# Six half-block inserts per key block in place of four, with VectorE's order rearranged

### What is the reference?

```python
mod = (_silu(c) @ wmod).reshape(1, 6, 1, -1)
sa, ca, ga, sb, cb, gb = (mod[:, i] for i in range(6))
ga, gb = (sign(g) * maximum(abs(g), 0.25) for g in (ga, gb))
h = _layernorm(x) * (1 + ca) + sa            # x: 1 x 2048 x 128
x = x + ga * attention(h)
h = _layernorm(x) * (1 + cb) + sb
x = x + gb * ffn(h)                          # hidden 384, weights int32 / 127

def attention(x):                            # 16 heads of 8
    v = log_map(mu, project(x))              # clip, square sum, root, arccosh, scale
    q, k, vv = (split_heads(v @ W.T) for W in (Wq, Wk, Wv))
    g = metric(x)                            # two tanh layers, scales q
    sc = einsum("bhqd,bhkd->bhqk", q * g, k) / sqrt(8)
    out = merge_heads(einsum("bhqk,bhkd->bhqd", softmax(sc), vv)) @ Wo.T
    return project(project(mu) + out * 0.1)
```

### What was edited?

Each later block now takes six inserts at six pairs in a row (3 to 8, 11 to 16, 19 to 24): two halves of the transposes, two of the keys, two of the values. Copies, splits and loads of the keys go by halves too, and scores and products wait for the half that they need. VectorE's program is put in the order of the inserts: the next block's centring stands behind the first half of the transposes, its normalising and clipping behind the second, its squares between the two halves of the values, the rest behind them. The three logarithms on ScalarE stand at steps 4, 21 and 37 instead of 5, 19 and 35. The other lines of the diff rename and index.

```diff
-TRANSPOSE_AT = {3: 1, 11: 2, 19: 3}
-KEYS_AT = {4: 1, 12: 2, 20: 3}
-VALUES_AT = {6: (1, 0), 7: (1, 1), 14: (2, 0), 15: (2, 1), 22: (3, 0), 23: (3, 1)}
-LOG_AT = {5: 1, 19: 2, 35: 3}
-
-
-def values_before(b):
+TRANSPOSES, KEYS, VALUES = range(3)
+
+
+INSERT_AT = {}
+for _b, _pair in ((1, 3), (2, 11), (3, 19)):
+    for _i, _what in enumerate((TRANSPOSES, TRANSPOSES, KEYS, KEYS, VALUES, VALUES)):
+        INSERT_AT[_pair + _i] = (_what, _b, _i % 2)
+LOG_AT = {4: 1, 21: 2, 37: 3}
+
+
+def before(b):
 
     return 2 * b - 1 if b else 0
...
-                load_k(0, g)
+                load_k(0, g, slice(0, BT), K_loaded[0][g])
             for dst, src in ((wg_i, wgt), (wu_i, wut), (wd_i, wdt)):
                 sp.dma_start(dst, src).then_inc(S["ffn_in"], 16)
             for b in range(1, NB):
-                sp.wait_ge(S["k_hi"], b + 1)
-                sp.wait_ge(S["k_mid"], b + 1)
-                sp.wait_ge(S["k_low"], b + 1)
-                for g in range(NG):
-                    load_k(b, g)
+                for half in range(2):
+                    sp.wait_ge(S["k_hi"], before(b) + half + 1)
+                    sp.wait_ge(S["k_mid"], before(b) + half + 1)
+                    sp.wait_ge(S["k_low"], before(b) + half + 1)
+                    for g in range(NG):
+                        load_k(b, g, slice(QT * half, QT * (half + 1)), K_half_loaded[b - 1][g][half])
...
+            def transposes(b, half, to):
+
+                pe.wait_ge(S["v_ready"], 2 * b + half + 1)
+                for t in range(2):
+                    ins = pe.transpose(to[:, P * t:P * (t + 1)], sp_tm[:, TPB * b + 2 * half + t, :], ident_sb)
+                ins.then_inc(S["vT_ps"], 1)
...
+                if p == 0 and b:
+                    pe.wait_ge(K_half_loaded[b - 1][g][t // 2], 16)
                 if pair:
                     pe.wait_ge(S["exped"], STEPS * p + 2 * pair - 1)
-                if p == 0 and pair - 1 in TRANSPOSE_AT:
-                    pe.wait_ge(S["vT_dve"], TRANSPOSE_AT[pair - 1] + 1)
-                if p == 0 and pair - 1 in KEYS_AT:
-                    pe.wait_ge(S["k_kept"], KEYS_AT[pair - 1])
-                if p == 0 and pair - 1 in VALUES_AT:
-                    of, half = VALUES_AT[pair - 1]
-                    pe.wait_ge(S["v_done"], values_before(of) + half + 1)
+                if p == 0 and pair - 1 in INSERT_AT:
+                    what, of, half = INSERT_AT[pair - 1]
+                    if what == TRANSPOSES:
+                        pe.wait_ge(S["vT_dve"], before(of) + half + 1)
+                    if what == KEYS:
+                        pe.wait_ge(S["k_kept"], 2 * (of - 1) + half + 1)
+                    if what == VALUES:
+                        pe.wait_ge(S["v_done"], before(of) + half + 1)
...
-                if p == 0 and g == 0 and t == 0:
-                    pe.wait_ge(S["v_done"], values_before(b + 1))
+                if p == 0 and g == 0:
+                    pe.wait_ge(S["v_done"], before(b) + t // 2 + 1 if b else 1)
...
-                if pair in TRANSPOSE_AT:
-                    transposes(TRANSPOSE_AT[pair])
-                if pair in KEYS_AT:
-                    b = KEYS_AT[pair]
-                    pe.wait_ge(S["exped"], 2 * pair)
-                    pe.wait_ge(S["vT_dve"], b + 1)
-                    pe.matmul(keys_bank(b), wk_sb, vT[:, b % 2, :], start=True, stop=True).then_inc(S["k_ps"], 1)
-                if pair in VALUES_AT:
-                    b, half = VALUES_AT[pair]
-                    pe.wait_ge(S["exped"], 2 * pair)
-                    values(b, values_bank(b, half), range(2 * half, 2 * half + 2))
+                if pair not in INSERT_AT:
+                    return
+                what, b, half = INSERT_AT[pair]
+                to = bank_of(what, b, half)
+                pe.wait_ge(S["exped"], 2 * pair)
+                if what == TRANSPOSES:
+                    transposes(b, half, to)
+                if what == KEYS:
+                    pe.wait_ge(S["vT_dve"], before(b) + half + 1)
+                    pe.matmul(to, wk_sb, vT[:, b % 2, QT * half:QT * (half + 1)], start=True, stop=True)\
+                        .then_inc(S["k_ps"], 1)
+                if what == VALUES:
+                    values(b, to, range(2 * half, 2 * half + 2))
...
+            def split_keys(b, half):
+
+                n = before(b) + half + 1
+                of = slice(QT * half, QT * (half + 1))
+                hi, mid, low = (k_parts[:, b, i, of] for i in range(PARTS))
+                dve.wait_ge(S["k_ps"], n)
+                dve.tensor_copy(k_f[:, of], bank_of(KEYS, b, half)).then_inc(S["k_kept"], 1)
+                dve.wait_ge(S["k_kept"], n - 1)
+                dve.tensor_copy(hi, k_f[:, of]).then_inc(S["k_hi"], 1)
+                dve.wait_ge(S["k_low"], n - 1)
+                k_left(n, k_f[:, of], hi, rk[:, of])
+                dve.wait_ge(S["k_left"], n)
+                dve.tensor_copy(mid, rk[:, of]).then_inc(S["k_mid"], 1)
+                k_low(n, rk[:, of], mid, low)
...
+            vec.after()
+            for t in range(TPB + 1, 2 * TPB):
+                vec.did(normalise(t))
+            vec.after()
+            vec.did(clip(tiles(1)))
+            vec.after()
+            for t in range(TPB, 2 * TPB):
+                square(t)
+            vec.after()
+            cosh(1)
+            dve.wait_ge(x_in[2], 16)
+            for t in range(2 * TPB, 3 * TPB):
+                statistics(t)
+            distance(1)
+            dve.wait_ge(x_in[3], 16)
+            for t in range(3 * TPB, NT):
+                statistics(t)
+            to_log(1)
+            factor(1)
+            moments(range(2 * TPB, NT))
+
             for b in range(1, NB):
-                vec.after()
-                if b > 1:
-                    for t in range(TPB * b, TPB * (b + 1)):
-                        centre(t)
+                following = range(TPB * (b + 1), TPB * (b + 2) if b < NB - 1 else TPB * (b + 1))
+                for half in range(2):
+                    dve.wait_ge(S["vT_ps"], 2 * b + half + 1)
+                    dve.tensor_copy(vT[:, b % 2, QT * half:QT * (half + 1)], bank_of(TRANSPOSES, b, half))\
+                        .then_inc(S["vT_dve"], 1)
+                    if b < NB - 1 and half == 0:
+                        for t in following:
+                            centre(t)
+                    if b < NB - 1 and half == 1:
+                        vec.after()
+                        dve.wait_ge(S["pow_out"], RSTD_REST + 1)
+                        for t in following:
+                            vec.did(normalise(t))
+                        vec.after()
+                        vec.did(clip(tiles(b + 1)))
+                split_keys(b, 0)
+                split_keys(b, 1)
+                keep_half(b, 0)
+                if b < NB - 1:
                     vec.after()
-                    dve.wait_ge(S["pow_out"], RSTD_REST + 1)
-                for t in range(TPB * b + (b == 1), TPB * (b + 1)):
-                    vec.did(normalise(t))
-                vec.after()
-                vec.did(clip(tiles(b)))
-                vec.after()
-                for t in range(TPB * b, TPB * (b + 1)):
-                    square(t)
-                vec.after()
-                cosh(b)
-                if b == 1:
-                    dve.wait_ge(x_in[2], 16)
-                    for t in range(2 * TPB, 3 * TPB):
-                        statistics(t)
-                else:
-                    keep_half(b - 1, 0)
-                distance(b)
-                if b == 1:
-                    dve.wait_ge(x_in[3], 16)
-                    for t in range(3 * TPB, NT):
-                        statistics(t)
-                else:
-                    keep_half(b - 1, 1)
-                to_log(b)
-                factor(b)
-                if b == 1:
-                    moments(range(2 * TPB, NT))
-                dve.wait_ge(S["vT_ps"], 2 * b + 2)
-                dve.tensor_copy(vT[:, b % 2, :], transposes_bank(b)).then_inc(S["vT_dve"], 1)
-                dve.wait_ge(S["k_ps"], b + 1)
-                dve.tensor_copy(k_f[:, :], keys_bank(b)).then_inc(S["k_kept"], 1)
-                dve.wait_ge(S["k_kept"], b)
-                dve.tensor_copy(k_parts[:, b, 0, :], k_f[:, :]).then_inc(S["k_hi"], 1)
-                dve.wait_ge(S["k_low"], b)
-                k_left(b, k_f[:, :])
-                dve.wait_ge(S["k_left"], b + 1)
-                dve.tensor_copy(k_parts[:, b, 1, :], rk[:, :]).then_inc(S["k_mid"], 1)
-                k_low(b)
-
-            keep_half(NB - 1, 0)
-            keep_half(NB - 1, 1)
+                    for t in following:
+                        square(t)
+                    vec.after()
+                    cosh(b + 1)
+                keep_half(b, 1)
+                if b < NB - 1:
+                    distance(b + 1)
+                    to_log(b + 1)
+                    factor(b + 1)
 
 
```

(89 more changed lines are left out.)

### What did one profiled run look like?

How to read it: one execution, slowest core, us unless ns; L and a number is a source line. 1 busy time by engine, 2 the same in 40 slices (tenths; PEclk the granted TensorE clock), 3 DMA queues, 4 the chain that set the end, 5 groups by cost and what they waited for, 6 DMA issues and landing times.

```text
span 127.7 us, 3569 instructions; the slowest of 8 cores (124.8 to 127.7 us)
## 1 busy us (share of the span) xinstructions
PE 105.3 (82%) x1502; PEld 55.2 (43%) x1502; DVE 67.0 (52%) x272; ACT 74.8 (59%) x94; POOL 21.6 (17%) x22
## 2 busy tenths in 40 slices
PE   5799947996999939999992999999999998776920
PEld 1144515543454514545442545456545454323810
DVE  6465788895175975032597422362910206787710
ACT  4013626506986926698790899868899998001300
POOL 8930560016031035000003500000000000021000
PEclk9999999999999995999999999999999999999997
DMA  3379200223480160000015000007000000000010
GB/s 73 73 161 288 89 0 0 57 59 92 104 201 25 26 143 3 5 0 5 3 31 133 5 0 5 0 5 158 11 0 5 0 5 0 0 5 0 0 49 0
DMA packets 5413, 5.81 MB, mean 45 GB/s; under 512 B 900, under 2 KB 4756, under 8 KB 5396
## 3 DMA queue, kind: packets, MB, share of 16 engines
q1 hardware_dynamic: 5108, 5.43, 17.3%
q10 hardware_dynamic: 288, 0.14, 0.5%
HBM read 2.73 MB, written 0.13 MB: 22 GB/s over the span
## 4 chain that ended last, share of the span: by engine, by line
PE 45%; ACT 21%; DVE 18%; issue 4%; POOL 3%; DMA 3%; DVEq 0%; ACTq 0%
ACT probs L403 18%; PE ps L528 12%; PE ps L544 11%; PE ps L422 7%; DMA cols<-columns_dram 3%; PE ps L558 3%; PE ps L471 2%; PE ps L624 2%; DVE h_tm L699 2%; DVE h_tm L694 2%; PE ps L464 2%; DVE junk_dve L705 1%; POOL pair_root L322 1%; POOL tail_small L342 1%; DVE rk L753 1%
## 5 line engine op out<-in xcount | busy, mean ns | idle before, releaser
L403 ACT ACTIVATE probs<-ps 128x1024 f32<-128x1024 f32 x64 | 62.2, 1021 | 19.6 <-PE ps L528 18.5
L544 PE MATMUL ps<-probs,V_op 128*32 128x256 f32 x512 | 35.1, 393 | 1.2 <-ACT probs L403 0.5
L528 PE MATMUL ps<-Q_op,K_op 32*128 32x256 bf16 x768 | 26.9, 270 | 7.2 <-DVE V_op L764 4.3
L528 PEld LDWEIGHTS ps<-Q_op,K_op 32*128 32x128 bf16 x768 | 17.7, 92 | 22.2 <-issue 14.1
L422 PE MATMUL ps<-ones_bf 128*128 128x512 bf16 x74 | 21.0, 432 | 2.9 <-DVE ones_bf L664 1.5
L544 PEld LDWEIGHTS ps<-probs,V_op 128*32 128x32 f32 x512 | 13.5, 110 | 15.7 <-ACT probs L403 5.2
L422 PEld LDWEIGHTS ps<-ones_bf 128*128 128x128 bf16 x74 | 7.7, 109 | 13.2 <-issue 4.1
L322 POOL TENSOR_TENSOR small<-small,half 128x4 f32<-128x4 f32 x4 | 4.0, 1009 | 41.5 <-DVE small L711 41.5
L342 POOL TENSOR_TENSOR tail_small<-tail_small,half 128x2 f32<-128x2 f32 x1 | 0.8, 801 | 39.9 <-DVE tail_small L932 39.9
L322 POOL TENSOR_TENSOR pair_root<-pair_in,half 128x8 f32<-128x8 f32 x4 | 6.5, 1637 | 4.4 <-DVE pair_in L726 4.4
L471 PE MATMUL ps<-w_att_sb,vT 128*128 128x128 f32 x32 | 5.8, 314 | 0.0
(11 more groups left out here) (147 smaller groups left out, 107.2 us busy)
## 6 DMA issues: line engine op xcount, KB each, us to landing
K_op<-k_parts SPq DMA_DIRECT2D x15, 128.0 KB, 2.7
x_tm<-x_dram SPq DMA_DIRECT2D x4, 256.0 KB, 4.9
Q_op<-q_parts SPq DMA_DIRECT2D x12, 48.0 KB, 2.0
wmod_sb<-wmod_dram SPq DMA_DIRECT2D x1, 256.0 KB, 5.7
w_att_sb<-w_att_dram SPq DMA_DIRECT2D x1, 192.0 KB, 5.2
wg_f<-wgt_dram SPq DMA_DIRECT2D x1, 192.0 KB, 2.7
wu_f<-wut_dram SPq DMA_DIRECT2D x1, 192.0 KB, 3.3
wd_f<-wdt_dram SPq DMA_DIRECT2D x1, 192.0 KB, 4.2
```

The source lines that it names most:

```text
L403: act.activation(probs[:, j % PROBS, :], score_slot(j), ACT.Exp).then_inc(S["exped"], 1)
L528: ins = pe.matmul(score_slot(2 * pair + i // 2)[:, i % 2, QT * k:QT * (k + 1)], K_op[rows, b, g, P * (t + k):P * (t + k + 1)], Q_op[rows, ...
L544: ins = pe.matmul(sums(g)[32 * i:32 * (i + 1), :], V_op[:, kt, VW * h:VW * h + 32], probs[:, (2 * pair + i // 2) % PROBS, at:at + QT], sta ...
```

### How fast was the old version?

| | |
|---|---|
| median of 3 runs | 129.25 us (129.16 to 129.53) |
| profiled execution | 129.5 us |
| its span, slowest core (3) | 127.7 us; the cores 124.8 to 127.7 |
| PE busy | 105.3 us, 82% |
| ACT busy | 74.8 us, 59% |
| DVE busy | 67.0 us, 52% |
| chain that ended last | PE 45%, ACT 21%, DVE 18%, issue 4% |
| the exponentials (L403) | 64, of 1021 ns each; 19.6 us idle ahead of them, 18.5 of it on the scores (L528) |
| mean granted TensorE clock, core 3 | 0.981 |

### What happened to the run time?

New time over old: 0.956, so faster.

The kernel takes 123.66 us (four runs, 123.37 to 123.92) against 129.39 us before (129.16 to 131.98), a ratio of 0.956 with a 95% interval of 0.953 to 0.960: 5.7 us less. The run of 131.98 us was a slow one, over 2% above the fastest of the same kernel, and the ratio is that of the fast runs. The profiled execution took 123.74 us, with cores' spans of 118.9 to 122.0 us.

A forecast was written before the change was run, and what follows sets the result against it. ScalarE's exponentials pace the loop except at inserts, where TensorE's work leaves ScalarE idle: 14.1 us before, about 6.6 after, so at most 7.5 us back, less 0.9 for VectorE's lateness. Forecast 122.6 us, range 121.3 to 124.9.

The forecast's parts named there:

- The late copies: Blocks 1 and 2: of 3.8 and 2.4 us extra ScalarE idle, most is waiting for VectorE's late copies; should go.
- block 3's 2.6 us: ScalarE's idle time in the stretch with block 3's inserts (2.63 us), taken as what the insert work itself costs.
- The clock: Block 1's stretch: granted clock averages 0.89, a dip following the idle stretch; should go with the late waits.
- The gain from halving: Inserts: six pieces hide some 0.2 us each, leaving about 2.1 us a block, 0.4 to 0.5 better than block 3.
- VectorE a little late: At some insert pieces VectorE comes a little late; 0.9 us taken off the gain for it.
- 6.6 us of idle time: ScalarE's idle time left after the change in the three insert stretches, about 3 x 2.2 us, from 14.1 before.
- the same 6.6 us: Expected saving: at most 7.5 us of ScalarE's idle time come back, less 0.9 us for VectorE's lateness.
- Loads of half keys: Half keys are loaded two to three pairs ahead of their first use, so no wait was expected there.

### Why was the prediction right, and which of its steps was not?

Called the loop here are the 32 pairs, from the first to the last exponential of a core.

**The outcome and its main cause.** The forecast was 122.6 us within 121.3 to 124.9, with faster at 0.94; 123.66 us came out, 5.7 us under the kernel before. The main cause is VectorE's new order, which copies each block's values out of the borrowed bank as soon as they are there. With that order and the logarithms' new steps, and all inserts whole as before, the kernel took 123.67 us. With the half inserts and the old order it took 134.47 us, slower than the kernel before, which took 129.70 us beside both. There VectorE began the next block's preparation just before the first values were done, the scores waited 3.02 us for the copy, and the clock fell on all cores.

**The late copies: right.** The prediction had ScalarE's idle time beyond block 3's 2.6 us as mostly a wait for copies that VectorE makes late, and had that wait go. Before, the first values of block 1 stood behind the next block's centring, clipping and squares, and the next scores waited 1.98 us for them; now VectorE waits for the values, 0.34 us. ScalarE's gaps there fell from 2.6 to 2.8 us in block 1 and 2.9 us in block 2 to 0.47. With unread matmuls put into both waits of the kernel before, so that the copies were late and the clock held, the kernel took 128.26 us and the loop 75.24 us; with the copies on time, the inserts still whole, 123.94 us and 70.69 us. So the new order, apart from the clock, is worth 4.5 us of the loop and 4.3 us of the kernel. The late copies of the first values make 2.0 us of that in block 1 and 2.3 us in block 2; the other 0.3 us stand at the transposes of block 1, where the logarithm moved too.

**The clock: right on six cores of eight, and worth 1.5 us of their loops.** The prediction took the granted clock of 0.89 in block 1's stretch for a consequence of the idling, and had it go with the wait. Filling both waits with unread matmuls took the dip away on all eight cores (loop 75.24 us, against 76.95 to 76.99 on the six cores that had it), and the kernel from 129.71 to 128.26 us (ratio 0.989, 0.981 to 0.998). Filling the first wait alone sent the dip on to the second on six cores. The two cores that kept their clock in the kernel before idled as long as the others, but their clock had fallen earlier, in the preparation of block 0; why an earlier fall spares the later one stays open. In the changed kernel TensorE is busy 15.7 of 16 us in these stretches, and its clock is 1.00. The Trainium skill, in "TensorE: Matmul & The Clock Gate", section "What's actually happening", says that the throttled state is the default and that activity releases it. The runs agree: the same loop with both waits filled has a granted clock of 1.00 throughout, the upper of the two levels.

**The gain from halving: wrong.** I had counted 0.4 to 0.5 us for each block, since a piece costs ScalarE its own length less some 0.2 us, and six pieces take that off more often than four. The 0.2 held (0.70 us of keys gave a gap of 0.46), but half a piece is longer than half, where I had taken their sum to stay as it was: the keys went from 1.12 to twice 0.70 us, the transposes from 0.66 or 0.74 to twice 0.44. VectorE's half copies took 0.42 us where I had 0.35 (0.69 for a whole one), and hid all the same. In block 3, where nothing was ever late, four whole inserts left gaps of 0.57, 0.89, 0.53 and 0.47 us, 2.46 in all, and six halves 0.36, 0.20, 0.46, 0.46, 0.47 and 0.47, 2.42 in all. The gain was 0.04 us for the block. With the order changed, the inserts whole and the logarithms at steps 4, 20 and 36, the loop took 70.69 us, the same as with halves (70.55 to 70.79).

**VectorE a little late: did not come.** I had taken off 0.9 us for VectorE being late at some pieces, and they were not lost: the copy of each piece ends under the product that follows. So a gain and a loss, neither of which came, largely cancelled in the sum, and that is luck: the forecast had 6.6 us of idle time and 0.9 us of lateness left, 7.5 in all, and the trace shows 7.24 to 7.47 us.

**From the loop to the kernel.** The forecast took the same 6.6 us off the loop and off the kernel. The loop gained 6.3 us, the kernel 5.7. In the profile before, the core that began its exponentials last (30.78 us) was one of the two without a dip in its loop; the core that ended its exponentials last, at 107.25 us, had begun them at 30.26. After, the last to end, at 101.50 us, had begun at 30.84, nearly the latest start of all. The difference of the ends, 5.75 us, is the kernel's. So 0.6 us of the loop's gain went to a later start on the core that ends last, for which the sum had nothing. The cores that start last in these two profiles are those whose granted clock was 0.57 from 20 to 24 us, in the preparation of block 0: one in the profile before and three in that after. In the experiments the clock fell there on other cores; what brings that fall was not tested.

**Loads of half keys: nearly free, as forecast.** I had expected no wait for them. On cores 4 and 6 alone, in block 2, one gap is longer than its 0.47 us, 0.58 and 0.70 us; on core 6 the trace shows the scores waiting 0.16 us for the load of the second half.

### What carries over to other kernels?

When an in-order engine both prepares future work and frees a buffer that others wait for, look at its order before cutting the work smaller: place each copy where its data arrive, and the preparation in the slack between. Compare a stretch that has the same inserts but no preparation (block 3 here) with those that have both; it gives the price of the inserts and what is left to win. Price the halves by a measured half where there is one, not by the whole divided by two. An idle wait of TensorE may be charged twice, in the wait and in slower matmuls behind it; unread matmuls in the wait tell the two apart (here 1.5 us of the loop for the clock, 4.3 us for the waits themselves).

### What did the runs show of the hardware?

- The clock can fall at a later wait when an earlier one is filled: with block 1's wait of 1.98 us filled, six of eight cores dropped at block 2's of 2.33 us; in the kernel before six cores dropped at the first, and none at the second. With halves and the old order, where the waits are about 3 us, all eight dropped in block 2 and four of them in block 1 as well.
- Cores that ran the same program and idled the same 1.98 us did not all drop. In the kernel before, the two that kept the upper level there had a granted clock of 0.72 from 18 to 24 us, the six that dropped one of 1.00. With block 1's wait filled, the two cores that did not drop in the loop had fallen in that earlier stretch too, but so had one of the six that did. In the changed kernel five of eight fell in that earlier stretch and none in the loop.
- At the lower level (1.2 GHz against 2.4) the product took 1.94 us in place of 1.07 and the scores 1.47 in place of 0.83, so about 1.8 times.
- Half the columns cost VectorE more than half the time. Subtracting in f32 for the split of the keys took 0.42 to 0.43 us on 256 columns, where 512 took 0.69. The Trainium skill, in "VectorE: DVE Perf Modes", section "The TRN2 errata — SBUF-src ops pay a fixed extra latency per instruction", has (N+151)/0.96 ns for an f32 addition of two tensors. An estimate from it is 691 ns for 512 columns and 424 for 256, and the trace agrees with both.
- One kernel had 3.9 to 4.0 us outside of its longest span in each execution, all others 1.8 us. The runs do not show why.
